# An audio-tower block on eight cores: the residual stream of a pair kept in one PSUM bank, key masks written from PSUM, and one pair's experts interleaved with the other pair's softmax

## The chip, the cores and the metric

The kernel runs on all 8 NeuronCores of one Trainium2 chip, each core on its own 16 of the 128 sequences. There is no traffic between cores. The metric is device time in microseconds (us) of the slowest core. Every core has a TensorE (PE, matrix products into PSUM), a VectorE (DVE), a ScalarE (ACT), a GpSimd (POOL) and a SyncE (SP, which only issues DMA here). PSUM is used as two tensors of four banks each, one per pair (below).

## What is computed

```
h = patches(x) @ tok_W.T + tok_b                       # 31 patches of 16 steps x 8 channels, width 192
n = layernorm(h)
q, k, v = split(n @ W_attn + b_attn)                   # 12 heads of 16
att = softmax(causal(q @ k.T / 4))                     # within one sequence
h = h + (att @ v) @ W_proj + b_proj
n = layernorm(h)
route_prob = softmax((n @ enc_w + enc_b) @ sw_w + sw_b) # 8 experts
e = argmax(route_prob)
out = h + max(route_prob) * (gelu(n @ w1[e] + b1[e]) @ w2[e] + b2[e])
```

All of it is float32 with a few exact 16-bit helpers (masks, marks, the identity).

## The kernel before

A sequence is padded to 32 rows, so four sequences fill the 128 partitions of a group. A core has four groups, taken as two pairs (p = 0, 1; g = 0, 1 is the group within the pair). Each pair owns four PSUM banks, `ba, bb, bc, bd` (`ps[p]`, 2 KB a row each). Nothing loops in hardware: every engine has one written-out queue of instructions, and semaphores order them between engines. An engine that waits holds up all that stands behind it in its queue, so the order of the calls at the end of each engine's block is what sets the schedule.

The stages of a pair, with their lines: `tokens` (L560, PE) and `embed` (L396, DVE) make h in SBUF; `row_stats`, `row_var` (L401 to L408, DVE), `rstd_of` (L245, POOL) and `centre` (L413, DVE) are a layer norm; `turn` (L567, L568, PE) and `turned` (L313, ACT) transpose it; `queries_keys` (L594 to L600, PE) makes all of k, then all of q, each from one part of 128 rows and one of 64; `add_bias` (L318, L319, ACT) brings them to SBUF. `keys` (L421, DVE, and for one slot of pair 1 L258, POOL) writes k four times, masked to one head in four each, so that one matmul gives four heads' scores. `scores_of` (L631, L641, PE) adds the causal mask and the scores in PSUM. Then the softmax: `less_top` (L437, L441), `exp_scores` (L354, ACT), `normalise` (L446 to L452), `turn_att` (L458), `even_clips` (L464, DVE) and `odd_clips` (L339, ACT). `attend` (L657), `y_turned` (L345) and `project` (L667, L671) lead to `residual` (L471, DVE). After the second norm come the `logits` (L680, L681, PE, from the transposed norm), `route` and `choose` (L475 to L492, DVE), `turn_marks` (L689), `marks` (L498), the experts' `first_product` (L697), `first_product_rest` (L702), `first_marks` (L710), `gelu` (L359), `second_bias` (L718) and `second_product` (L725), and `result` (L509) with the store.

All eight experts are computed for every row; what is not chosen is pushed to a large negative value before the gelu. `fold` (PE L613 to L621, DVE L428 to L430) precomputes the router's matrix, its bias, and one row that holds the value bias through `W_proj` plus `b_proj`; it stands in PE's queue between the tokens and pair 0's transpose, and waits for the transfers `router_rows`, `proj_w` and `later_rows`. `keep_awake` (L732) issues matmuls on zeros that nothing reads. PE's queue puts both pairs' attention first and then the experts of both pairs, which overlap each other:

## Time and profile before

| what | value |
|---|---|
| time, median of 3 runs | 64.62 us (64.24 to 64.80) |
| profiled execution, slowest core, span | 62.5 us (cores 60.7 to 62.5) |
| PE busy | 49.8 us, 80% |
| DVE busy | 29.8 us, 48% |
| POOL busy | 21.9 us, 35% |
| ACT busy | 18.0 us, 29% |
| DMA | 2.87 MB, nearly all in the first 13 us and the last 5 |

The busy share of PE counts the dummy matmuls too. Which engine bounds a stage has to be read by stage, from what the others wait for.

### The profile page before, as it was taken

To read this page: it belongs to the slowest core of one execution; us is meant where nothing else is said; L and a number is where in the kernel's file an instruction comes from. 1 tells how busy PE (TensorE), PEld (TensorE's weight loads), DVE (VectorE), ACT (ScalarE), POOL (GpSimd) and SP (SyncE) were. 2 spreads that over 40 slices of the span, in tenths; PEclk is the share of its full clock that TensorE was granted. 3 is DMA by queue.
4 is the path that set the end of the run, shared out by engine and by line. 5 is a ranking of instruction groups with operands and counts; after the bars stand their busy time and mean duration, and the time that the engine had idled before them with its cause. 6 is when DMAs were issued, how large, how long until landed. Compare 5 with 4: busy or idle time off the path is not lost.

```text
span 62.5 us, 1517 instructions; the slowest of 8 cores (60.7 to 62.5 us)
## 1 busy us (share of the span) xinstructions
PE 49.8 (80%) x522; PEld 31.7 (51%) x522; DVE 29.8 (48%) x99; ACT 18.0 (29%) x40; POOL 21.9 (35%) x32
## 2 busy tenths in 40 slices
PE   0989022999999899999378958289999999999920
PEld 0317021665354465465065617078855775887900
DVE  1006772060005349599998998305772340522220
ACT  0350000003003701843709990230003470272000
POOL 3677405969100000597600000400399089000000
PEclk9999999555579999999999999999999999999999
DMA  0498898200000000000000000000000000000311
GB/s 0 117 337 155 218 288 285 119 2 0 0 0 0 0 10 0 5 0 5 0 0 10 0 5 10 0 0 0 0 0 0 10 0 0 0 0 0 131 63 63
DMA packets 1816, 2.87 MB, mean 46 GB/s; under 512 B 208, under 2 KB 1424, under 8 KB 1808
## 3 DMA queue, kind: packets, MB, share of 16 engines
q1 hardware_dynamic: 1376, 1.97, 10.1%
q10 hardware_dynamic: 432, 0.80, 5.1%
q8 instruction: 4, 0.07, 0.5%
q14 instruction: 4, 0.03, 0.2%
HBM read 2.38 MB, written 0.39 MB: 44 GB/s over the span
## 4 chain that ended last, share of the span: by engine, by line
PE 47%; DVE 14%; issue 13%; DMA 12%; ACT 4%; SPq 3%; POOL 1%; DVEq 0%; ACTq 0%; POOLq 0%
DMA later<-later_rows 12%; PE ps L725 9%; PE ps L697 6%; PE ps L702 4%; PE ps L732 3%; PE ps L598 3%; PE ps L594 2%; PE ps L567 2%; ACT prob L354 2%; PE ps L680 2%; DVE scores L441 2%; PE ps L681 2%; DVE den L446 2%; PE ps L710 2%; DVE att_bd L464 2%
## 5 line engine op out<-in xcount | busy, mean ns | idle before, releaser
L732 PE MATMUL ps<-blank 128*128 128x512 bf16 x20 | 7.3, 506 | 1.6 <-DVE blank L390 1.6
L245 POOL TENSOR_TENSOR rstd<-var_eps,half 128x2 f32<-128x2 f32 x4 | 2.8, 706 | 16.1 <-DVE var_eps L408 16.1
L274 POOL TENSOR_TENSOR l_exp<-euler,l_diff 128x16 f32<-128x16 f32 x2 | 5.8, 2900 | 1.9 <-DVE l_diff L481 1.9
L725 PE MATMUL ps<-w_s,gT 128*128 128x192 f32 x32 | 6.0, 336 | 0.0
L421 DVE TENSOR_SCALAR k_bd<-k,first 128x384 f32<-128x384 f32 x7 | 2.8, 460 | 6.1 <-ACT k L319 6.1
L725 PEld LDWEIGHTS ps<-w_s,gT 128*128 128x128 f32 x32 | 5.1, 190 | 0.5 <-issue 0.5
L258 POOL TENSOR_SCALAR k_bd<-k,first 128x384 f32<-128x384 f32 x1 | 1.6, 1625 | 9.9 <-ACT k L319 9.9
L732 PEld LDWEIGHTS ps<-blank 128*128 128x128 bf16 x20 | 2.1, 119 | 4.3 <-issue 3.6
L657 PE MATMUL ps<-att_bd,v 64*32 64x64 f32 x192 | 2.4, 225 | 2.3 <-DVE att_bd L464 1.4
L313 ACT COPY xnT<-ps 128x512 f32<-128x512 f32 x2 | 1.2, 587 | 10.0 <-PE ps L568 10.0
L697 PE MATMUL ps<-x2T,w_s 128*128 128x256 f32 x16 | 4.0, 392 | 0.0
L509 DVE SCALAR_TENSOR_TENSOR o<-ps,p_top,h 128x192 f32<-128x192 f32 x4 | 1.7, 418 | 4.5 <-PE ps L725 4.5
L657 PEld LDWEIGHTS ps<-att_bd,v 64*32 64x32 f32 x192 | 2.1, 105 | 3.2 <-issue 3.2
L359 ACT ACTIVATE gT<-ps,first 128x256 f32<-128x256 f32 x8 | 3.1, 476 | 1.9 <-PE ps L710 1.9
L313 ACT COPY x2T<-ps 128x512 f32<-128x512 f32 x2 | 1.2, 587 | 7.1 <-PE ps L568 7.1
L598 PE MATMUL ps<-xnT,qkv_s 64*128 64x256 f32 x8 | 3.2, 484 | 0.0
L594 PE MATMUL ps<-xnT,qkv_s 128*128 128x256 f32 x8 | 3.2, 482 | 0.0
L697 PEld LDWEIGHTS ps<-x2T,w_s 128*128 128x128 f32 x16 | 2.9, 189 | 0.5 <-issue 0.2
L396 DVE TENSOR_TENSOR h<-ps,first 128x192 f32<-128x192 f32 x4 | 1.3, 356 | 3.8 <-PE ps L560 3.8
L318 ACT ACTIVATE k<-ps,first 128x256 f32<-128x256 f32 x2 | 1.0, 476 | 7.0 <-PE ps L600 7.0
L437 DVE TENSOR_REDUCE top<-ps 128x12 f32<-128x384 f32 x4 | 2.0, 548 | 1.9 <-PE ps L641 1.9
L613 PE MATMUL ps<-encoder 64*128 64x8 f32 x4 | 0.6, 251 | 2.8 <-DMA encoder<-router_rows 2.8
(105 smaller groups left out, 97.9 us busy)
## 6 DMA issues: line engine op xcount, KB each, us to landing
qkv_s<-qkv_w ACTq DMA_DIRECT2D x1, 576.0 KB, 7.8
w_s<-w SPq DMA_DIRECT2D x1, 512.0 KB, 8.5
w_s<-w SPq DMA_DIRECT2D x1, 384.0 KB, 9.0
xT<-x_t SPq DMA_DIRECT2D x2, 128.0 KB, 3.0
proj_s<-proj_w SPq DMA_DIRECT2D x1, 192.0 KB, 8.0
out<-o SPq DMA_DIRECT2D x1, 192.0 KB, 2.1
out<-o SPq DMA_DIRECT2D x2, 96.0 KB, 1.7
first<-first_rows ACTq DMA_DIRECT2D x1, 107.0 KB, 3.3
```

The costliest lines, as they stand in the source:

```text
L245: pool.tensor_tensor(rstd[p][:, k, :], var_eps[p][:, k, :], half[:], ALU.pow).then_inc(rs, 1)
L274: pool.tensor_tensor(l_exp[p][:], euler[:], l_diff[p][:], ALU.pow).then_inc(lexp_sb, 1)
L313: act.copy(dst[p][:], halves(b[p])).then_inc(done, 1)
L359: act.activation(gT[p][:, j, :], pre(p, j), ACT.Gelu, bias=b1[:, j:j + 1]).then_inc(g_sb, 1)
L421: mm = dve.tensor_scalar(k_bd[p][:, n, :], k[p][:], slot[:, n:n + 1], None, ALU.mult)
L594: pe.matmul(b[:, 0:PW], w[:, wa:wa + P], a, start=True, stop=False, skip_group_check=True)
L598: pe.matmul(b[:, 0:PW], w2[:, wa:wa + P], a2, start=False, stop=True, skip_group_check=True)
L657: mm = pe.matmul(b[j * TP:(j + 1) * TP, i * HALF:(i + 1) * HALF], v[p][rows, g, m, n].rearrange("p s d -> p (s d)"), att_bd[p][rows, unit( ...
L697: pe.matmul(pre(p, j), w1_s[:, j % 2, j * P:(j + 1) * P], x2T[p][:, j % 2, :], start=(j < 2), stop=False, skip_group_check=True)
L702: pe.matmul(pre(p, j), rest(j % 2, w1_s)[:, j * P:(j + 1) * P], rest(j % 2, x2T[p]), start=False, stop=False, skip_group_check=True)
L725: mm = pe.matmul(dst, gT[p][:, j, cols(g)], w2_s[:, j, :], start=False, stop=(n == NJ - 1), skip_group_check=True)
L732: pe.matmul(b, blank[:, 0:P], blank[:], start=True, stop=True, skip_group_check=True)
```

## The change

Eleven things are changed together.

1. **Residual in PSUM.** `stream(p)` is bank 0 of a pair, 2 x 200 columns: the two groups' 192 columns and 8 logits each. The token bias enters as a matmul of a row of ones with `tok_b` (`token_bias`), the tokens accumulate on it, and `project` accumulates on it too. The additions `embed`, `add_proj_b` and `residual` on DVE and POOL go; the norms read PSUM, and ACT copies the finished stream to SBUF once (`residual`).
2. **Logits in the same columns.** The router's matrix is centred (`router_mean`, `centre_router`) and folded into the projection and the token weights (`fold_weights`, `folds`, `token_logits`). `logits` goes; `route` scales 8 columns by the rstd instead.
3. **Fold.** It is cut in three: only its router part, which waits for a smaller `encoder`, stands ahead of pair 0's transpose. Nothing there waits for a projection or a later transfer. The transfers are split and reordered; `qkv_w` comes in two halves on two queues.
4. **Queries and keys** of a pair are interleaved, step by step, instead of k first and then q.
5. **Key masks of pair 0** are made by DVE straight from PSUM, bias and mask in one operation, eight of them; those of pair 1 by ACT (two slots) and POOL (two).
6. **Softmax by group** instead of by partition half; a third of the score matmuls is issued behind a wait of its own.
7. `attend`, `y_turned`, `project` and the second transpose work on one group at a time.
8. `y_turned` adds the value bias. It has two instructions a group.
9. The zeroing of v moves from POOL to DVE; POOL's causal mask is 32 columns wide instead of 384 and is made wide by the matmul's access pattern.
10. **Order.** Pair 0's residual, second norm, routing and experts stand among pair 1's softmax and attention, on PE, DVE and ACT.
11. The dummy matmuls have other counts and places.

The core of the diff:

```diff
+            def token_bias(p):
+                pe.wait_ge(ones_set, 1)
+                pe.wait_ge(load["bias"], 16)
+                pe.matmul(stream(p)[:, :, 0:D], ones[:], tok_b[:].unsqueeze(1).to_broadcast([1, 2, D]), start=True, stop=False,
+                          skip_group_check=True)
...
+            def keys_of_pair_0():
+                dve.wait_ge(load["first"], 16)
+                dve.wait_ge(k_ps, 1)
+                for n in range(SLOTS):
+                    dve.tensor_scalar(k_bd[0][:, n, 0:PW], ps[0][:, 1, 0:PW], qk_b[:, 0:1], slot[:, n:n + 1],
+                                      ALU.add, ALU.mult)
+                    mm = dve.tensor_scalar(k_bd[0][:, n, PW:], ps[0][:, 1, PW:PW + P], qk_b[:, 2:3], slot[:, n:n + 1],
+                                           ALU.add, ALU.mult)
+                mm.then_inc(kbd_sb[0], 1)
...
+            def first_keys_of_pair_1():
+                act.wait_ge(k_sb, 1)
+                act.activation(k_bd[1][:, 0, :], k[1][:], ACT.Copy, scale=slot[:, 0:1])
+                act.activation(k_bd[1][:, 1, :], k[1][:], ACT.Copy, scale=slot[:, 1:2]).then_inc(kbd_sb[1], 1)
...
+            def project(p, g):
+                pe.wait_ge(fold_sb, 1)
+                pe.wait_ge(yT_sb, 2 * p + g + 1)
+                pe.wait_ge(ones_rows[p], 1)
+                pe.matmul(stream(p)[:, g], yT[p][:, g, 0, :], proj_s[:, 0, :], start=False, stop=False, skip_group_check=True)
+                mm = pe.matmul(stream(p)[:, g], yT[p][0:YB, g, 1, :], proj_s[0:YB, 1, :], start=False, stop=True,
+                               skip_group_check=True)
...
             pe.wait_ge(blank_set, 1)
-            keep_awake(bc[0], 6)
-            tokens(0)
-            tokens(1)
-            fold()
-            pe.wait_ge(consts, 3)
-            turn(0, bb, xn, xn_sb, xnT_ps)
-            keep_awake(bc[0], 4)
+            keep_awake(ps[0][:, 2], 5)
+            for p in PAIRS:
+                token_bias(p)
+            for p in PAIRS:
+                tokens(p)
+            fold_router()
+            keep_awake(ps[0][:, 1], 6)
+            pe.wait_ge(ident_set, 1)
+            turn_rows(0)
+            router_mean()
             queries_keys(0)
```

What that does to the queues, in VectorE's first. The place is from pair 0's last softmax step to pair 0's second norm; the digit at the end of a name is the pair (x20 is x2 of pair 0). Before:

```order
L464 TENSOR_SCALAR att_bd0<-attT0,first 128x12x32 x2
L437 TENSOR_REDUCE top1<-ps1 128x12 x2
L441 TENSOR_TENSOR scores1<-ps1,top1 128x384 x2
L446 TENSOR_REDUCE den1<-prob1 128x12 x2
L449 RECIPROCAL rden1<-den1 128x12 x2
L452 TENSOR_TENSOR att1<-prob1,rden1 128x384 x2
L458 STREAM_TRANSPOSE attT1<-att1 128x384 x2
L464 TENSOR_SCALAR att_bd1<-attT1,first 128x12x32 x2
L471 TENSOR_TENSOR h0<-ps0,hb0 128x192 x2
L401 BN_STATS stats0<-h0 128x6 x2
```

The same place in the changed kernel:

```order
L489 TENSOR_REDUCE top1<-ps1 128x12 x2
L492 TENSOR_TENSOR scores1<-ps1,top1 128x384 x2
L430 BN_STATS stats0<-ps0 128x6 x2
L435 BN_AGGR mv0<-stats0 128x2 x2
L437 TENSOR_SCALAR var_eps0<-mv0 128x2
L498 TENSOR_REDUCE den1<-prob1 128x12 x2
L442 TENSOR_SCALAR x20<-h0,mv0,rstd0 128x192 x2
L522 SCALAR_TENSOR_TENSOR logit0<-h0,rstd0,route_b 128x8 x2
```

Pair 0's statistics, norm and routing have moved from behind pair 1's softmax into the middle of it, and pair 1's sums now stand behind a wait for pair 0's projection.

ScalarE's queue around pair 0's exponentials, before:

```order
L318 ACTIVATE k1<-ps1,first 128x256
L319 ACTIVATE k1<-ps1,first 128x128
L354 ACTIVATE prob0<-scores0 128x384 x2
L318 ACTIVATE q1<-ps1,first 128x256
L319 ACTIVATE q1<-ps1,first 128x128
L345 COPY yT0<-ps0 128x384
```

And there in the changed kernel:

```order
L324 ACTIVATE k1<-ps1,first 128x256
L325 ACTIVATE k1<-ps1,first 128x128
L333 ACTIVATE k_bd1<-k1,first 128x384
L334 ACTIVATE k_bd1<-k1,first 128x384
L349 ACTIVATE prob0<-scores0 128x384 x2
L324 ACTIVATE q1<-ps1,first 128x256
L325 ACTIVATE q1<-ps1,first 128x128
L359 COPY proj_s<-ps1 128x8
```

Two key masks of pair 1 now stand ahead of pair 0's exponentials, and the folded weights behind pair 1's queries.

TensorE's queue in its last part, before (from pair 0's expert products on):

```order
L697 MATMUL ps1<-x2T1,w1_s 128x256 x4
L702 MATMUL ps1<-x2T1,w1_s 128x256 x4
L689 MATMUL ps1<-ident_h,chosen1 24x128 x2
L718 MATMUL ps0<-b2_parts,chosenT0 128x192 x2
L725 MATMUL ps0<-w2_s,gT0 128x192 x4
L710 MATMUL ps1<-othersT1,off 128x256 x4
```

In the changed kernel (from pair 0's marks on):

```order
L777 MATMUL ps0<-othersT0,off 128x256 x4
L784 MATMUL ps0<-b2_parts,chosenT0 128x192 x2
L736 MATMUL ps1<-att_bd1,v1 32x64 x24
L791 MATMUL ps0<-w2_s,gT0 128x192 x4
L736 MATMUL ps1<-att_bd1,v1 32x64 x24
L746 MATMUL ps1<-proj_s,yT1 128x200
L747 MATMUL ps1<-proj_s,yT1 128x200
L797 MATMUL ps1<-blank 128x512 x2
L746 MATMUL ps1<-proj_s,yT1 128x200
L747 MATMUL ps1<-proj_s,yT1 128x200
L791 MATMUL ps0<-w2_s,gT0 128x192 x4
L797 MATMUL ps1<-blank 128x512 x6
```

Pair 0's second product used to share the end with pair 1's first product; it has moved among pair 1's attention and projection, and pair 1's expert stages now stand alone behind them.

## Rows read from the trace of the kernel before

**Rows 1.** The page: span, busy time, granted TensorE clock in 40 slices.

```profile
span 62.5 us, 1517 instructions; the slowest of 8 cores (60.7 to 62.5 us)
PE 49.8 (80%) x522; PEld 31.7 (51%) x522; DVE 29.8 (48%) x99; ACT 18.0 (29%) x40; POOL 21.9 (35%) x32
PEclk9999999555579999999999999999999999999999
```

**Rows 2.** Timeline, core 0: start, us, engine, line, names, [idle before, releaser].

```profile
1.60 2.72 PE L732 MATMUL ps<-blank 128*128 128x512 bf16 x6 [1.60 <-DVE blank L390]
4.57 1.54 PE L560 MATMUL ps<-tok_w_s,xT 128*128 128x192 f32 x8 [0.26 <-DMA tok_w_s<-tok_w]
8.04 0.67 DVE L413 TENSOR_SCALAR xn<-h,mv,rstd 128x192 f32<-128x192 f32 x2 [0.34 <-POOL rstd L245]
8.95 0.58 PE L613 MATMUL ps<-encoder 64*128 64x8 f32 x4 [2.83 <-DMA encoder<-router_rows]
11.04 0.93 PE L618 MATMUL ps<-proj_s,later 128*128 128x192 f32 x2 [1.29 <-DMA later<-later_rows]
15.44 1.06 PE L594 MATMUL ps<-xnT,qkv_s 128*128 128x256 f32 x2
19.48 1.41 DVE L421 TENSOR_SCALAR k_bd<-k,first 128x384 f32<-128x384 f32 x4 [5.38 <-ACT k L319]
```

**Rows 3.** Timeline of core 5: the tokens.

```profile
5.07 2.90 PE L560 MATMUL ps<-tok_w_s,xT 128*128 128x192 f32 x8 [0.74 <-DMA tok_w_s<-tok_w]
```

**Rows 4.** Chain that ended last, core 0: start, us, what.

```profile
18.53 0.63 PE ps L594 x2
19.53 0.63 PE ps L598 x2
42.71 0.32 PE ps L680 x2
49.79 1.92 PE ps L697 x8
51.71 1.06 PE ps L702 x8
```

**Rows 5.** Timeline, core 0: the softmax of both pairs and pair 0's second norm.

```profile
22.82 1.02 DVE L437 TENSOR_REDUCE top<-ps 128x12 f32<-128x384 f32 x2 [1.94 <-PE ps L641]
25.42 0.94 ACT L354 ACTIVATE prob<-scores 128x384 f32<-128x384 f32 x2
25.77 1.62 POOL L258 TENSOR_SCALAR k_bd<-k,first 128x384 f32<-128x384 f32 x1 [9.87 <-ACT k L319]
26.96 1.00 DVE L446 TENSOR_REDUCE den<-prob 128x12 f32<-128x384 f32 x2
29.28 1.04 PE L732 MATMUL ps<-blank 128*128 128x512 bf16 x4
31.37 1.01 DVE L437 TENSOR_REDUCE top<-ps 128x12 f32<-128x384 f32 x2
34.44 0.89 PE L667 MATMUL ps<-proj_s,yT 128*128 128x192 f32 x4 [0.21 <-ACT yT L345]
37.34 0.62 DVE L471 TENSOR_TENSOR h<-ps,hb 128x192 f32<-128x192 f32 x2
40.09 0.67 DVE L413 TENSOR_SCALAR x<-h,mv,rstd 128x192 f32<-128x192 f32 x2 [0.98 <-POOL rstd L245]
40.90 0.30 PE L567 MATMUL ps<-ident,x 128*128 128x128 f32 x1 [1.40 <-DVE x L413]
```

**Rows 6.** Timeline, core 0: pair 1's routing, first and last step, and the end.

```profile
49.35 0.17 DVE L475 TENSOR_TENSOR logit<-ps,route_b 128x16 f32<-128x16 f32 x1 [0.87 <-PE ps L681]
49.66 1.57 ACT L359 ACTIVATE gT<-ps,first 128x256 f32<-128x256 f32 x4 [0.73 <-PE ps L710]
50.73 0.21 DVE L492 TENSOR_TENSOR chosen<-cand,c_top 128x48 bf16<-128x48 f32 x1
56.98 2.87 PE L725 MATMUL ps<-w_s,gT 128*128 128x192 f32 x16
```

More of the change, by code:

```diff
@@ L96, in audio_tower @@
         b1 = first[:, B1:B1 + NJ]
-        proj_b = later[:, PROJ_B:PROJ_B + D]
-        v_b = later[:, V_B:V_B + 2]
-        sw_b = later[:, SW_B:SW_B + E]
-        encoder = sb("encoder", [R, ROUTER])
+        v_b = first[:, V_B:V_B + 2]
+        sw_b = first[:, SW_B:SW_B + E]
+        mean = first[:, MEAN:MEAN + 1]
+        encoder = sb("encoder", [R, ENCODER])
         enc_b = encoder[:, ENC_B:ENC_B + 1]
@@ new lines, in y_turned, with residual @@
+            def y_turned(p, g):
+                act.wait_ge(yT_ps, 2 * p + g + 1)
+                for i, rows in ((0, slice(0, P)), (1, slice(0, HALF))):
+                    mm = act.activation(yT[p][rows, g, i].rearrange("p (r t) -> p r t", r=2),
+                                        ps[p][rows, 1:3, i * HALF:(i + 1) * HALF], ACT.Identity, bias=v_b[rows, i:i + 1])
+                mm.then_inc(yT_sb, 1)
+            def residual(p):
+                act.wait_ge(bn2, 2 * p + 2)
+                act.copy(h[p][:], stream(p)).then_inc(h2_sb, 1)
@@ new lines, in less_top, with sums @@
+                for g in range(2):
+                    dve.wait_ge(sc_top, 2 * p + g + 1)
+                    dve.tensor_tensor(scores[p][:, units(g)], bank(p, g), wide(top[p][:, units(g)], TP),
+                                      ALU.subtract).then_inc(sc_sb, 1)
+            def sums(p):
+                for g in range(2):
+                    dve.wait_ge(pr_sb, 2 * p + g + 1)
+                    dve.tensor_reduce(den[p][:, units(g)], prob[p][:, units(g)], AX_X, ALU.add).then_inc(den_sb, 1)
@@ L527, in _ @@
             less_top(1)
+            second_norm_stats(0)
+            sums(1)
+            second_centre(0)
+            route(0)
+            choose(0)
             normalise(1)
+            marks(0)
             turn_att(1)
             even_clips(1)
[L531 to L541 removed]
+            route_prob(0)
+            second_norm_stats(1)
+            for g in range(2):
+                result(0, g)
+            second_centre(1)
             route(1)
@@ L544, in _ @@
             marks(1)
-            for p in PAIRS:
-                route_prob(p)
-            for p in PAIRS:
-                for g in range(2):
-                    result(p, g)
+            route_prob(1)
+            for g in range(2):
+                result(1, g)
         @block.tensor
@@ L610, in fold, with fold_router @@
+                for g in range(2):
+                    mm = pe.matmul(dst[:, g], rest(0, xnT[p])[:, cols(g)], rest(0, w), start=False, stop=True,
+                                   skip_group_check=True)
+                mm.then_inc(v_ps, 1)
+            def fold_router():
                 pe.wait_ge(load["router"], 16)
-                f = bc[1]
+                f = ps[1][:, 1]
                 for n in range(2):
@@ L750, in _ @@
-            attend(0)
-            values(1)
-            project(0)
-            keep_awake(bc[0], 4)
-            attend(1)
-            keep_awake(bc[0], 2)
-            turn(0, bd, x2, x2_sb, x2T_ps)
-            project(1)
-            logits(0)
+            keep_awake(ps[0][:, 3], 4)
+            attend(0, 0)
+            keep_awake(ps[0][:, 3], 3)
+            attend(0, 1)
+            project(0, 0)
+            keep_awake(ps[0][:, 3], 2)
+            project(0, 1)
+            keep_awake(ps[0][:, 3], 9)
@@ L759, in _ @@
+            turn_x2(0, 0)
+            turn_x2(0, 1)
             first_product(0)
-            first_product_rest(0, range(NJ // 2))
-            turn(1, bd, x2, x2_sb, x2T_ps)
-            first_product_rest(0, range(NJ // 2, NJ))
             turn_marks(0)
-            logits(1)
+            first_product_rest(0)
             first_marks(0)
+            second_bias(0)
+            attend(1, 0)
+            second_product(0, 0)
+            attend(1, 1)
+            project(1, 0)
+            keep_awake(ps[1][:, 3], 2)
@@ L815 @@
     first[:, B1:B1 + NJ] = b1.reshape(NJ, P).T
[L816 to L820 removed]
+    first[:, V_B] = b_attn[2 * D:2 * D + P]
+    first[0:HALF, V_B + 1] = b_attn[2 * D + P:]
+    first[:, SW_B:SW_B + E] = sw_b
+    first[:, MEAN] = 1.0 / D
+    router = np.zeros((R, ENCODER), np.float32)
     router[:, ENC_B] = enc_b
```

623 lines of the change are left out of this document (328 added, 295 removed).

## The prediction

> **What bounds the kernel now.** I read the page first: PE is busy 80% of 62.5 us, DVE 48%, and the granted clock drops to half in slices 8 to 11 [rows 1]. So neither engine is simply full, and the stages have to be taken one by one on the timeline.
>
> *Front, to 22.8 us.* Pair 0's normalised rows are being written at 8.04 and are done at 8.7, but nothing transposes them: PE stands in `fold`, first for `router_rows` (2.83 us idle), then for `later_rows` until 11.04, and then works at half rate; its queries and keys begin only at 15.44 [rows 2]. This is a wait by queue order. It brings DVE to pair 0's scores at 22.82 [rows 5]. Call that moment T0.
>
> *Middle, 22.8 to 40.8.* DVE is the bound: pair 0's sums at 26.96, pair 1's scores at 31.37 straight behind pair 0's softmax, and pair 0's residual at 37.34 straight behind pair 1's softmax, although PE began its projection at 34.44 [rows 5]. The norm ends at 40.76.
>
> *End, 40.9 to 59.9.* PE runs without a gap through the products, and its last block ends at 56.98 + 2.87 = 59.85 [rows 6]. Two pairs' experts overlap here, so the waits for gelus and marks of one are covered by the other. The remaining 2.65 us to the span's end are the last result and its store. They stay.
>
> **The change, costed as a path.** I follow the path from stage to stage, each as a length after T0, and compare the end of PE's last block with 59.85.
>
> *Stage 1, start to T0.* Five dummies end at 1.6 + 5 x 0.43 = 3.75 (six took 2.72 less a tail [rows 2]). The two bias matmuls (384 columns, contraction over one row) are not in the trace; between 0.48 us (four products of 256 columns in 1.92 [rows 4]) and 1.4 us (1.5 times that at half clock) each. I take 0.8: done at 5.3. Tokens took 1.54 on core 0 but 2.90 on core 5 [rows 2, 3], the early clock differing by core; I take 2.3: 7.6. The router fold is three matmuls of 8 columns, 0.32 each [rows 4], its encoder table half as large as before and asked for behind smaller ones: 8.55. Six dummies at 0.21 (four in 1.04 less a tail [rows 5]) to 0.43: 1.6, so 10.15. DVE has the first norm by then, since only its statistics wait for tokens that are 1 to 1.5 us later than before, and the residual's two additions (0.3 each, by the like pair at 37.34 [rows 5]) are gone. Transpose 0.5, first copy 0.4, mean 0.64 partly under it: `queries_keys(0)` starts at 11.25 rather than 15.44.
>
> Before, a large product of 0.63 with its halves took 1.00 at full clock (18.53 to 19.53), a tile twice that, two tiles 4.0 [rows 4]. A single 64-row product of 256 columns cost 0.63 there, but eight instructions of L702, four such products whose row halves alternate, took 1.06, 0.27 each [rows 4]. The new order alternates halves. 2 x 0.5 for the big ones, 0.75 for the halves, 0.55 + 0.4 for the rests: 2.8 for both, and k is then ready at the end rather than half-way. k at 14.05.
>
> DVE now masks from PSUM. Before, four masks of 384 columns from SBUF took 1.41 [rows 2]; PSUM sources ran at 0.31 for 192 columns (L471) and 0.50 for 384 (L437) [rows 5], so 256 and 128 columns are about 0.37 and 0.24, and eight operations 2.45. If PSUM were as fast as SBUF it would be 1.6. In exchange ACT's copy of k (about 0.8) is off this path. The Trainium skill (VectorE: DVE Perf Modes, Why PSUM operands drop a tier) says that a float32 operation with a PSUM operand runs at the single rate, which speaks against this edit; by it the sum keeps 2.45, by the SBUF row it would be 0.85 us less. The query copy is hidden under the masks, as are pair 1's transpose and pair 0's values (PE, 1.9 us). Then mask matmuls 0.35, scores 0.9, one wait between own and cross scores 0.15, hand-over 0.1: **T0 = 18.1, 4.7 us earlier.** Bounds: 17.4 with warm tokens and dummies, 19.6 with all of them at half rate.
>
> *Stage 2, T0 to pair 1's scores on DVE.* Before 8.55 (22.82 to 31.37). Now k of pair 1 is ready at 2.8; ACT copies it (0.75), makes two masks (384 columns, 0.47 each by the exponentials [rows 5]; I take 1.15 with the wait) and only then starts pair 0's exponentials: 4.85, sums on DVE at 5.4 instead of 4.14. This is late and new. `keys(1)`, 1.41 before, has left DVE, which is why the pair-0 softmax ends at 9.9. PE in the meantime: fold 1.9 (six of 0.32), values 1.4 (four of 192 columns, eight took 2.87 [rows 6]). ACT: exponentials to 5.9, q 0.8, three tiny copies 0.7, so the folded weights at 7.4; token logits 4 x 0.32 = 1.3, mask and scores 1.5: pair 1's scores at **10.3**. POOL's two masks (2 x 1.62 [rows 5]) end at 6.9 and are hidden. So 1.75 us of the 4.7 go back.
>
> *Stage 3, to pair 0's first product.* PE: dummies 0.85, attend half 0.55, ACT's two-part copy 0.8, attend 0.55, project 0.9, dummies 0.4, project 0.9, with hand-overs 5.1, so the stream is ready at 15.4. DVE is done with pair 1's `less_top` at 12.4 and idles 3 us with pair 1's sums queued behind the wait. From residual to normalised rows took 2.8 before (37.96 to 40.76 [rows 5]); with pair 1's sums inside and one addition less it ends at 18.4; transposes and copies: first product at **19.35**.
>
> *Stage 4, to pair 1's stream.* First product 1.95, marks, rest 1.06, mask 0.55: 22.9. DVE runs routing (49.35 to 50.94 for pair 1 [rows 6], so 1.6, 1.8 with the second scaling), `normalise(1)` 1.5 (the softmax from 26.96 to 31.37 less sums, turn and clips at 1.0 each [rows 5]), marks, then turn and clips to 24.0. ACT must do pair 0's four gelus (1.57 [rows 6]) before pair 1's odd clips, so `attend(1, 0)` waits until 25.0, about 1.5 us of PE idle. Attend, pair 0's second product half (1.5), attend, project, dummies, project: **29.95**.
>
> *Stage 5, to the last product.* The norm 2.8, covered by pair 0's other half and six dummies (1.5 + 1.3); transpose and copy 0.9; first product 1.95; marks 0.2; rest 1.06; mask 0.55; bias 0.27; two dummies 0.43; second product 2.85 [rows 6]. Sum 11.05, **T0 + 41.0 = 59.1**. Nothing of pair 0 is left to fill the waits here, but there are few: the gelus (1.6) trail the mask by less than bias, dummies and product.
>
> *Sum.* -4.7 + 1.75 on the way to pair 1's scores, the rest shorter or longer as above: 59.1 against 59.85, -0.75 us. 62.5 becomes 61.75 in the profiled execution. The median of the runs is 2.12 above that span; I carry that over: **63.8 us**, 1.2% less.
>
> **Rivals.**
> *A. The early clock holds (better).* If PE, which no longer idles 2.8 + 1.3 us in front, is at full clock from the tokens on, T0 is 17.4 (-0.7), and if masks from PSUM cost only the 1.6 us of the SBUF rate, 0.85 more comes off the path: 62.2. For it: in core 0 the clock fell only after that idling [rows 1, 2]. Against: core 5 ran slow from the start [rows 3].
> *B. No overlap in the new queries and keys (slower).* The one place is `queries_keys`. If the alternation gives nothing, each costs 4.0 instead of 2.8, k is 1.2 later, and both calls are on the path: +2.4 - 0.75 gives 66.2. It decides from 3.2 us a call on (2 x 0.4 eats the gain). Against it: L702. For it: two of four steps write different banks, which L702 does too, but in fewer switches.
> *C. Pair 1's experts alone at the end (slower).* The exposed chain after pair 1's stream is longer than 11.05, since hand-overs of 0.1 to 0.3 that were covered are not; at +2 us 65.8. From +0.75 on the gain is gone.
> *D. It does not do what it says.* Pair 0's experts are interleaved, but the front's gain is eaten by DVE waiting at `stats0` and by ACT's key masks: within 0.6 us of 64.62.
> *E. The clock falls in the new waits (slower).* Stage 4 has a PE wait of 1.5 us and the norms of both pairs leave PE with dummies alone. If that halves the clock for the products that follow, pair 1's last 2.85 us of products and the 1.5 before them would double: 63.8 + 4.3 = 68.1. Against it: an idle stretch of 1.40 us did not lower it before [rows 1, 5]; the fall came with 2.83 and 1.29 us idle close together [rows 1, 2]. The Trainium skill (TensorE: Matmul & The Clock Gate, HAM oscillation) describes the same mechanism, idle gaps between groups of products that send the array back to the half clock each time.
>
> **How the numbers follow.** Forecast 0.38 (own range 63.0 to 64.6); A 0.20; B 0.10; C 0.13; D 0.14; E 0.05. A change of about 1% is what a measurement of this kernel can tell from none. Faster by more than 1% (below 63.97) takes A and 0.30 of the forecast: 0.50. Same: D, 0.08 of the forecast and 0.03 of C: 0.25. Slower: B, E and 0.10 of C: 0.25. The range takes A's far side and C, and leaves out most of B and E: 61.8 to 65.9.
>
> **What would show it.** PE's first large query product at 11 to 11.5; k ready 2.8 us later; DVE's first top reduction at 17.4 to 19.6; pair 0's sums 5.4 after it; pair 1's tops at 10.3; the idle time of about 3 us before `stats0` from PSUM; an attention wait of 1.5 us on ACT's clips of pair 1; 11 us from the last projection to the last product. A T0 above 19 makes the forecast wrong, and so does a half clock after it.

## The result and the profile after

| | before | changed |
|---|---|---|
| time, median (lowest to highest) | 64.68 us (64.24 to 64.80) | 73.23 us (72.97 to 73.43) |
| ratio, 95% interval | | 1.133 (1.126 to 1.141): slower |
| span of the profiled core | 62.5 us | 70.9 us |
| T0 on core 0 | 22.82 | 23.30 |
| end of PE's last block, core 0 | 59.85 | 68.50 |
| T0 to that end | 37.03 | 45.20 |

The forecast was 63.8 us (61.8 to 65.9). The kernel is 13% slower, well outside the range and on the other side.

The time is that of the slowest core, and in some executions one or two cores of the eight run for several microseconds at half clock while the others do not, so I give beside the time the median of the core spans over all executions of a run ("median core": 62.2 to 62.5 us for the kernel before, 70.3 for the changed one). The kernel before, run again beside the runs below, took 65.2 to 65.4 us and not 64.7, so a run's ratio says more than its time against this table.

The page of the changed kernel (core 6), beside [rows 1]:

```profile
span 70.9 us, 1616 instructions; the slowest of 8 cores (67.7 to 71.2 us)
PE 58.9 (83%) x549; PEld 39.1 (55%) x549; DVE 29.5 (42%) x96; ACT 21.0 (30%) x55; POOL 18.4 (26%) x32
PEclk9999999999999999985699999996555899999999
```

DVE and POOL do less than before, PE is busy 9 us longer for 27 more instructions, and two dips of the granted clock stand in the last row, in the middle and late; before there was one, in the front. A granted clock of 0.50 is the lower of its two levels (1.2 GHz), 1.00 the upper (2.4 GHz). Part of PE's extra time is therefore the same work at half rate.

The front of core 0, beside [rows 2], with start and duration in us:

```profile
3.83 2.92 PE L606 MATMUL ps<-tok_b,ones 1*128 1x384 f32 x4
6.69 2.93 PE L613 MATMUL ps<-tok_w_s,xT 128*128 128x192 f32 x8
10.93 2.74 PE L797 MATMUL ps<-blank 128*128 128x512 bf16 x6
15.13 1.10 PE L642 MATMUL ps<-xnT,qkv_s 128*128 128x256 f32 x4
17.38 0.45 PE L653 MATMUL ps<-xnT,qkv_s 64*64 64x128 f32 x8
17.94 0.54 DVE L464 TENSOR_SCALAR k_bd<-ps,first 128x256 f32<-128x256 f32 x1 [2.51 <-PE ps L653]
20.71 0.41 DVE L466 TENSOR_SCALAR k_bd<-ps,first 128x128 f32<-128x128 f32 x1
23.30 1.02 DVE L489 TENSOR_REDUCE top<-ps 128x12 f32<-128x384 f32 x2 [2.18 <-PE ps L720]
```

The wait in `fold` is gone, and PE has hardly a gap before the queries and keys. Yet these start at 15.13 against 15.44 before, since all that stands ahead of them runs at half rate: tokens take 2.93, where core 0 took 1.54 before, and six dummies take 2.74. Tokens take 2.93 on all eight cores. Before, they took 1.54 on core 0, 1.96 on core 7, 2.49 on core 2 and 2.77 to 2.90 on the other five, so the rate of core 0 was the exception there already.

### The profile page after: what moved, and what is told of

Read it like the earlier page. It is cut to its first block, busy times and chain, and to the rows that moved or that the text cites. A ratio compares the mean times of both kernels' runs of the same rounds, so it can differ in the third digit from the quotient of the medians.

```text
span 70.9 us, 1616 instructions; the slowest of 8 cores (67.7 to 71.2 us)
## 1 busy us (share of the span) xinstructions
PE 58.9 (83%) x549; PEld 39.1 (55%) x549; DVE 29.5 (42%) x96; ACT 21.0 (30%) x55; POOL 18.4 (26%) x32
## 4 chain that ended last, share of the span: by engine, by line
PE 69%; DVE 10%; ACT 8%; issue 6%; POOL 2%; DVEq 0%; ACTq 0%; POOLq 0%
PE ps L797 12%; PE ps L791 8%; PE ps L765 6%; PE ps L736 5%; PE ps L613 4%; PE ps L606 4%; PE ps L746 3%; PE ps L642 3%; PE ps L770 3%; DVE k_bd L464 3%; PE ps L713 2%; PE ps L747 2%; POOL rstd L255 2%; DVE k_bd L466 2%; DVE stats L430 2%
## 5 line engine op out<-in xcount | busy, mean ns | idle before, releaser
L797 PE MATMUL ps<-blank 128*128 128x512 bf16 x39 | 13.1, 475 | 1.6 <-DVE blank L423 1.6
L430 DVE BATCH_NORM_STATS2 stats<-ps 128x6 f32<-128x192 f32 x8 | 2.5, 357 | 19.0 <-PE ps L747 13.6
L797 PEld LDWEIGHTS ps<-blank 128*128 128x128 bf16 x39 | 3.9, 111 | 6.4 <-issue 4.6
L791 PE MATMUL ps<-w_s,gT 128*128 128x192 f32 x32 | 7.3, 386 | 0.0
L791 PEld LDWEIGHTS ps<-w_s,gT 128*128 128x128 f32 x32 | 6.2, 224 | 0.6 <-issue 0.4
L736 PE MATMUL ps<-att_bd,v 64*32 64x64 f32 x192 | 3.9, 281 | 2.5 <-ACT att_bd L353 1.9
L366 ACT ACTIVATE yT<-ps,first 128x128 f32<-128x128 f32 (+1 forms) x8 | 2.6, 360 | 8.4 <-PE ps L736 8.4
L498 DVE TENSOR_REDUCE den<-prob 128x12 f32<-128x384 f32 x4 | 2.2, 553 | 3.1 <-ACT prob L349 3.1
L464 DVE TENSOR_SCALAR k_bd<-ps,first 128x256 f32<-128x256 f32 x4 | 2.1, 535 | 2.6 <-PE ps L653 2.6
L613 PEld LDWEIGHTS ps<-tok_w_s,xT 128*128 128x128 f32 x8 | 2.4, 330 | 1.1 <-issue 1.1
L613 PE MATMUL ps<-tok_w_s,xT 128*128 128x192 f32 x8 | 2.9, 547 | 0.0
L606 PE MATMUL ps<-tok_b,ones 1*128 1x384 f32 x4 | 2.9, 882 | 0.0
```

The source lines that it names most:

```text
L366: mm = act.activation(yT[p][rows, g, i].rearrange("p (r t) -> p r t", r=2), ps[p][rows, 1:3, i * HALF:(i + 1) * HALF], ACT.Identity, bias= ...
L430: dve.bn_stats(stats[p][:, k, g, :], stream(p)[:, g, 0:D]).then_inc(bn, 1)
L464: dve.tensor_scalar(k_bd[0][:, n, 0:PW], ps[0][:, 1, 0:PW], qk_b[:, 0:1], slot[:, n:n + 1], ALU.add, ALU.mult)
L606: pe.matmul(stream(p)[:, :, 0:D], ones[:], tok_b[:].unsqueeze(1).to_broadcast([1, 2, D]), start=True, stop=False, skip_group_check=True)
L613: mm = pe.matmul(stream(p)[:, g, 0:D], xT[:, cols(2 * p + g)], tok_w_s[:], start=False, stop=False, skip_group_check=True)
L736: mm = pe.matmul(ps[p][j * TP:(j + 1) * TP, 1 + r, i * HALF:(i + 1) * HALF], v[p][rows, g, m, n].rearrange("p s d -> p (s d)"), att_bd[p][ ...
```

## Where the time went after T0

PE's middle and late stretches on core 0. First DVE's waits and the end, then PE, then windows of PE alone (stretch, length, busy time with its instructions, granted clock, DMA share, GB/s).

```profile
32.74 1.02 DVE L489 TENSOR_REDUCE top<-ps 128x12 f32<-128x384 f32 x2 [0.39 <-PE ps L720]
39.55 0.63 DVE L430 BATCH_NORM_STATS2 stats<-ps 128x6 f32<-128x192 f32 x2 [4.86 <-PE ps L747]
65.58 2.92 PE L791 MATMUL ps<-w_s,gT 128*128 128x192 f32 x16
```

```profile
29.59 1.03 PE L620 MATMUL ps<-tok_r,xT 128*128 128x8 f32 x8 [0.79 <-ACT tok_r L361]
32.51 1.89 PE L797 MATMUL ps<-blank 128*128 128x512 bf16 x4
39.28 2.11 PE L797 MATMUL ps<-blank 128*128 128x512 bf16 x9
49.52 1.10 PE L736 MATMUL ps<-att_bd,v 64*32 64x64 f32 x48 [1.93 <-ACT att_bd L353]
50.56 2.93 PE L791 MATMUL ps<-w_s,gT 128*128 128x192 f32 x8
56.95 1.46 PE L791 MATMUL ps<-w_s,gT 128*128 128x192 f32 x8
```

```profile
33.00:36.00 3.00, 3.00 (x55) 0.63 0.00 0
48.00:51.00 3.00, 1.48 (x49) 0.65 0.00 0
51.00:54.00 3.00, 3.00 (x47) 0.50 0.02 5
```

The products of L791 are the clearest gauge: eight take 2.93 at 50.56, right behind PE's wait of 1.93 us on ACT's clips (the wait that the prediction had at 1.5), and eight take 1.46 at 56.95; the last sixteen, 2.92 at 65.58, are at full rate again. Four dummies at 32.51 take 1.89, where nine at 39.28 take 2.11. All eight cores are at half clock somewhere between 31 and 37 us, and cores 0, 1 and 6 a second time near 49 to 56. On cores 2, 3, 4 and 7 the clock fell already at 20 to 22 us, ahead of T0. Core 7 stayed low from 20 to 36.5 us; it has the lowest clock and the longest span, though its T0 of 21.39 is the earliest of all:

```profile
core 0: 71.1 us, clock 0.928
core 7: 71.2 us, clock 0.879
```

So there were two questions: why the front stays slow, and what of the 8.2 us more after T0 is clock and what is order. I read the answers on core 0's path and on the median core.

## Experiments

Theories: (1) the front is slow because of the two bias matmuls, either by their own length, or (1a) since PE stays at half rate behind them; (2) reading the keys from PSUM makes DVE late; (3) experts of pair 0 ahead of pair 1's attention cost more than they hide; (4) the half clock after PE's new waits is the main loss. The rival to each is that its part is harmless. In the diffs `...` marks lines left out.

**The bias rows.** Two kernels leave the token bias out of the computation: one without its matmuls, one with seven more dummies in their place.

```diff
-            keep_awake(ps[0][:, 2], 5)
-            for p in PAIRS:
-                token_bias(p)
+            keep_awake(ps[0][:, 2], 12)
```

(The first keeps 5 there.)

> The changed kernel without its two token bias matmuls (it leaves the token bias out of the result). Theory 1, the front is late by these matmuls and by the half clock behind them: they took 2.92 us at half rate, so DVE's first top reduction (T0, 21.4 to 25.4 us over the cores of the changed kernel) comes at least 2.9 us earlier on every core, 18.5 to 22.5, and the time falls from 73.2 to 70.0 or below. Theory 2, the front is hidden by something else (the norm on DVE and POOL, the weight transfers): T0 moves by less than 1 us and the time stays above 72.2.

> As e1_no_bias_rows, and the 2.9 us of the bias matmuls are filled with seven more 128-row dummy matmuls (the token bias is left out of the result). It tells apart what the bias matmuls cost as length and as a cause of the half clock. Theory 1a, the array stays at the half clock because these matmuls do little: tokens start at about 6.7 us as before, but at full rate (1.5 us instead of 2.9), and so do the fold and dummies behind them; T0 is 3 to 6 us earlier than in the changed kernel, time 68 to 70.5. Theory 1b, only the length counts: tokens at half rate (2.9), T0 as in the changed kernel within 1 us, time 72.5 to 74.

Measured: 72.53 us (71.63 to 74.64, median core 69.2) without them, 71.79 us (70.08 to 73.45, median core 68.0) with dummies. Core 0 of the first and then of the second:

```profile
5.92 2.90 PE L615 MATMUL ps<-tok_w_s,xT 128*128 128x192 f32 x8 [2.02 <-DMA tok_w_s<-tok_w]
```

```profile
1.61 5.28 PE L799 MATMUL ps<-blank 128*128 128x512 bf16 x12 [1.61 <-DVE blank L423]
6.68 1.58 PE L615 MATMUL ps<-tok_w_s,xT 128*128 128x192 f32 x8
8.96 1.47 PE L799 MATMUL ps<-blank 128*128 128x512 bf16 x6
12.15 1.10 PE L644 MATMUL ps<-xnT,qkv_s 128*128 128x256 f32 x4
```

Leaving the matmuls out gives little: PE then waits 2.02 us for `tok_w`, tokens stay at 2.90, and T0 is 19.5 to 24.5 us over the cores (24.49 on core 0, later than the 23.30 with the matmuls), where at least 2.9 us less on every core was expected. Dummies in the same place, which end at about the same time (6.89 against 6.75), make tokens 1.58 and the next dummies 1.47, and the large products start at 12.15 instead of 15.13. Tokens take 1.46 to 1.86 on all eight cores, and T0 is 20.2 to 21.2, against 21.4 to 25.4. So it is not the length of the bias matmuls but what PE did in those 3 us: behind float32 products with one row of contraction it stayed at half rate, as it did behind the wait, and behind the dummies it did not. Theory 1a holds in the trace, and explains 3 us of the front. The dummies differ from the bias matmuls in type (bf16) and in columns (512) as well as in rows, and no run separates these. The time missed the 68 to 70.5 expected: every core still had its half-clock stretches behind T0 (42.5 to 45.1 us from T0 to the end).

**Experts last.** The order of before (attention and projection of both pairs, then the experts of both together) on all four engines, with everything else of the change kept.

```diff
             project(0, 1)
-            keep_awake(ps[0][:, 3], 9)
+            keep_awake(ps[0][:, 3], 4)
+            attend(1, 0)
+            keep_awake(ps[0][:, 3], 3)
+            attend(1, 1)
+            keep_awake(ps[0][:, 3], 2)
+            project(1, 0)
             turn_x2(0, 0)
             turn_x2(0, 1)
+            project(1, 1)
...
-            attend(1, 0)
-            second_product(0, 0)
-            attend(1, 1)
-            project(1, 0)
...
```

> The changed kernel with the order of before from pair 1's softmax on: DVE, ACT, POOL and PE take both pairs' attention first and the experts of both pairs together at the end (dummy matmuls adapted). Theory A, the new order costs: with pair 1's experts alone at the end 11.3 us pass from its stream to the last product, and DVE idles 4 us ahead of pair 0's statistics; with the old order the stretch from pair 1's top reduction to the last product is about the 28.5 us of before instead of 32.3 to 35.8, and the time falls from 73.2 to 67.5 to 70. Theory B, the order is neutral and the loss lies in the front and the clock: 72.5 to 74.5.

Measured: 71.96 us, ratio to before 1.113 (1.098 to 1.128), median core 69.3. The time lies between the ranges of the two theories. So the new order by itself is at most a small part, or something else stands in the way of the old one. It does: from pair 1's tops to pair 0's statistics it is now 9.3 us, because pair 1's exponentials sit behind the copies of y on ACT (core 5):

```profile
35.14 0.73 ACT L366 ACTIVATE yT<-ps,first 128x128 f32<-128x128 f32 x2 [3.00 <-PE ps L733]
37.60 0.93 ACT L349 ACTIVATE prob<-scores 128x384 f32<-128x384 f32 x2
```

**Experts last, exponentials first.** The same, with ACT's exponentials of each pair ahead of the copies.

```diff
-            keys_of_pair_1()
-            first_keys_of_pair_1()
             exp_scores(0, 0)
             exp_scores(0, 1)
+            keys_of_pair_1()
+            first_keys_of_pair_1()
...
-            for g in range(2):
-                y_turned(0, g)
             exp_scores(1, 0)
             exp_scores(1, 1)
+            for g in range(2):
+                y_turned(0, g)
```

> e3_experts_last with one more thing undone, ACT's order: pair 0's exponentials ahead of pair 1's keys, and pair 1's exponentials ahead of pair 0's two y copies, which wait for the attention. In e3 9.4 us passed from pair 1's top reduction to pair 0's second statistics (6.5 before). Theory A, this is ACT's order: 6.0 to 6.8 us now, and pair 0's sums 4.2 us after its tops instead of 5.0; the time falls by 3 us from e3's ratio of 1.113 to about 1.07. Theory B, ACT is waited for elsewhere: ratio 1.10 or more.

Measured: 72.98 us in the median, ratio 1.119 (1.113 to 1.126), but 67.87 us in the profiled execution, median core 65.5. In the four executions of 73.0 us one or two cores had a span of 71.4 at clock 0.83 while the others had 63 to 66; the ratio rests on these, and 67.87 is 1.04 times its own before of 65.27. In the profiled one, T0 to pair 1's tops is 8.64, as before (8.55), tops to pair 0's statistics 6.3 (6.0 to 6.8 was expected), and tops to the end 29.7. The expected ratio of 1.07 did not come. The typical core gains almost 4 us against the run above; the time does not, because of the one core that falls.

**Keys from SBUF.** ACT copies pair 0's keys, and DVE makes four masks of 384 columns instead of eight operations from PSUM.

```diff
-                    dve.tensor_scalar(k_bd[0][:, n, 0:PW], ps[0][:, 1, 0:PW], qk_b[:, 0:1], slot[:, n:n + 1],
-                                      ALU.add, ALU.mult)
-                    mm = dve.tensor_scalar(k_bd[0][:, n, PW:], ps[0][:, 1, PW:PW + P], qk_b[:, 2:3], slot[:, n:n + 1],
-                                           ALU.add, ALU.mult)
+                    mm = dve.tensor_scalar(k_bd[0][:, n, :], k[0][:], slot[:, n:n + 1], None, ALU.mult)
```

> The changed kernel with pair 0's key masks made as before: ACT copies k with its bias, DVE masks 384 columns four times from SBUF. In the changed kernel the eight operations from PSUM took 3.2 us. Theory A, the PSUM masks are no gain: ACT 0.8 plus DVE 1.5 us give 2.3, pair 0's tops come up to 0.8 us earlier, the query copy, behind the key copy on ACT, ends 1.7 us after the products and is hidden; time 72.0 to 73.0. Theory B, the direct way saves: time 73.7 to 74.5.

Measured: 74.31 us (72.73 to 74.98), median core 69.4. On core 0 the products start at 15.13 as in the changed kernel, so the rest compares directly:

```profile
18.77 1.41 DVE L465 TENSOR_SCALAR k_bd<-k,first 128x384 f32<-128x384 f32 x4 [3.41 <-ACT k L325]
22.35 1.02 DVE L487 TENSOR_REDUCE top<-ps 128x12 f32<-128x384 f32 x2 [2.18 <-PE ps L718]
```

T0 is 22.35 instead of 23.30. Even with ACT's copy ahead of them the masks are done 0.95 us sooner (20.18 against 21.12), so the way from PSUM costs 0.95 us. Its eight operations take 3.2 us in all (17.94 to 21.12), where 2.45 was predicted. The Trainium skill (VectorE: DVE Perf Modes, Why PSUM operands drop a tier) says that an operand in PSUM keeps a float32 operation at the single rate. The rows agree in sign: four operations from SBUF took 1.41. They are half as many, so a part of the 3.2 can be the number of operations. The time missed the 72.0 to 73.0 expected and did not follow the 0.95 us. From T0 to the end it was 43.6 to 46.5 us over the cores, and the first large products took 2.07 on five cores (half rate), against one in the changed kernel. No run ties these clock differences to the edit.

**Filling PE's waits.** Dummies in three places where PE waited: ahead of pair 0's scores, of the token logits and of pair 1's attention.

```diff
+                if p == 0:
+                    pe.wait_ge(router_sb, 1)
+                    keep_awake(ps[1][:, 1], 6)
                 pe.wait_ge(q_sb, p + 1)
...
+            pe.wait_ge(v_sb, 1)
+            keep_awake(ps[0][:, 3], 5)
             for p in PAIRS:
...
+            pe.wait_ge(v_sb, 2)
+            keep_awake(ps[1][:, 3], 9)
             attend(1, 0)
```

> The changed kernel with dummy matmuls in three waits of PE: 6 ahead of pair 0's scores (PE idled 1.35 us there), 5 ahead of the token logits (0.8 us), 9 ahead of pair 1's first attention half (1.9 us). Theory D, the half clock between 19 and 24, 31 and 34, and 49 and 56 us comes from these idle stretches: the granted clock stays 1.00 from 15 us on, the stretch from pair 1's top reduction to the last product is 32.3 us on every core (31.9 to 35.8 in the changed kernel) and the time falls from 73.2 to 70 or 71. Theory N, it comes from the narrow matmuls themselves (32 columns of weights, 8 columns of data): the dips stay where they are and the time is 73 to 75.

Measured: 70.91 us (70.77 to 71.87), ratio 1.087 (1.079 to 1.094), median core 67.15. The granted clock of core 0 and the rows that answer to the ones above:

```profile
33.00:36.00 3.00, 2.41 (x101) 1.00 0.01 3
48.00:51.00 3.00, 3.00 (x105) 1.00 0.02 5
51.00:54.00 3.00, 2.94 (x28) 1.00 0.00 0
```

```profile
23.30 1.02 DVE L489 TENSOR_REDUCE top<-ps 128x12 f32<-128x384 f32 x2 [2.18 <-PE ps L723]
32.68 1.02 DVE L489 TENSOR_REDUCE top<-ps 128x12 f32<-128x384 f32 x2 [0.32 <-PE ps L723]
38.23 0.63 DVE L430 BATCH_NORM_STATS2 stats<-ps 128x6 f32<-128x192 f32 x2 [3.61 <-PE ps L750]
48.93 1.56 PE L794 MATMUL ps<-w_s,gT 128*128 128x192 f32 x8
61.66 2.92 PE L794 MATMUL ps<-w_s,gT 128*128 128x192 f32 x16
```

With 20 dummies more, nothing removed and the same T0, the end moves from 68.50 to 64.58. The eight products that took 2.93 take 1.56. This is the cleanest result of the study: 3.9 us of core 0 are half clock behind T0 that the dummies removed, as expected. The Trainium skill (TensorE: Matmul & The Clock Gate, HAM oscillation) tells of idle gaps between groups of matmuls that send the array back to the half clock. The rows agree for the late dip of core 0, which began during the wait of 1.93 us; the middle one began at about 32, 2 us behind the wait of 0.79. The dummies fill the waits and also stand among the narrow products, so this run does not tell which of the two counted; two later runs show a fall without any wait. From T0 to the end every core now needs 41.3 us, and so the front decides which core is last: core 2 reaches T0 at 25.28 and has a span of 69.2, core 1 reaches it at 21.19 and has 65.1.

**Both repairs.** Dummies for the bias (left out as above) and the three fills.

> The changed kernel with both clock remedies: the bias matmuls as 128-row dummies (e2; the token bias is left out of the result) and the waits filled (e5). It measures what is left of the change once TensorE holds its full clock from the tokens on. From e2's T0 of 20.2 to 21.2, e5's 9.4 us to pair 1's tops and 31.9 to 32.0 us from there to the last product, the last product ends at 61.5 to 62.6 on every core, 2 to 3 us later than in the kernel before, although T0 is 2 us earlier: time 66.5 to 68.5. If more than the clock and this path is at work, above 69; if the clock was all, below 65.

Measured: 69.41 us (66.08 to 70.50), median core 64.1. The profiled execution took 66.08, with all eight spans between 63.2 and 64.5; T0 is 19.3 to 20.6. The front of core 0 and pair 0's tops:

```profile
5.96 1.46 PE L615 MATMUL ps<-tok_w_s,xT 128*128 128x192 f32 x8
20.61 1.02 DVE L489 TENSOR_REDUCE top<-ps 128x12 f32<-128x384 f32 x2 [2.18 <-PE ps L725]
58.96 2.92 PE L796 MATMUL ps<-w_s,gT 128*128 128x192 f32 x16
```

T0 is 2.69 us earlier than in the run above and the end 2.70 earlier: the two repairs add up, and the path from T0 to the end is again 41.3 us. What is left, 66.1 against 65.2 of the kernel before on the same chip, is neither the front nor the clock (and this run leaves the token bias out). Expected was 66.5 to 68.5. In three of the five executions one or two cores fell to 0.925 to 0.95 in the mean and took 67.8 to 68.9.

**Order and fills together.** Experts last and exponentials first, with the first two of the three fills (the third place does not exist in that order).

> e6 with dummy matmuls in the waits ahead of pair 0's scores and the token logits. In e6 the profiled execution ended its last product at 63.7 us at the latest, but four of five executions took 73.0 against its 67.9. Theory D, the others had half-clock stretches (two of them fit, e5's fill took them away): all executions within 1 us, 66.5 to 68.5, some cores still slower between 50 and 53 us. Theory N, not the clock: again 73.

Measured: 70.18 us (68.56 to 71.21), ratio 1.063 (1.047 to 1.079), median core 64.8 against 67.15 with the fills alone. Core 0:

```profile
23.02 1.02 DVE L487 TENSOR_REDUCE top<-ps 128x12 f32<-128x384 f32 x2 [2.18 <-PE ps L720]
38.70 0.63 DVE L428 BATCH_NORM_STATS2 stats<-ps 128x6 f32<-128x192 f32 x2 [0.23 <-PE ps L747]
59.12 2.87 PE L791 MATMUL ps<-w_s,gT 128*128 128x192 f32 x16
```

From T0 to the end of the last block (61.99) it is 39.0 us instead of 41.3. So experts between the two attentions, with ACT's order that goes with them, cost 2.3 us. The cost lies behind pair 0's statistics: up to them the changed order is the quicker one (14.9 against 15.7 us from T0), from them to the end it is 3.1 us longer (26.4 against 23.3). I did not separate it further. The fills have a length of their own here: from T0 to pair 1's tops it is 9.38 us with them and was 8.64 without. The expectation, all executions within 1 us at 66.5 to 68.5, missed. The page of core 2 shows the one that fell (span 69.7 us); the others have 64.6 to 65.0, except core 4 with 67.0 at full clock and a T0 of 25.39:

```profile
PEclk9999999999999999999999999999996555899999
```

**All of it.** The bias matmuls behind the tokens, so that the computation is whole, ten dummies in front, and the run above.

```diff
             for p in PAIRS:
-                token_bias(p)
-            for p in PAIRS:
                 tokens(p)
+                token_bias(p)
```

> The changed kernel with what the runs point to: bias matmuls behind the tokens and ten dummies in front, exponentials first on ACT, both experts last, dummies in the waits ahead of the scores and of the token logits. All of the computation is there. Theory: T0 20 to 21 (21.4 to 25.4 in the changed kernel), then 8.6 us to pair 1's tops and 29 us to the last product: time 63 to 65, about the time of before. If the changed kernel's loss lay elsewhere: above 68.

Measured: 71.06 us (68.07 to 72.76), median core 64.15. Single cores again fell: in the four executions the slowest core had 66.5 to 71.2 at clock 0.85 to 0.90. T0 was 20.0 to 22.5, and from T0 to the end it was 39.0 us on six cores of the profiled execution, 40.4 and 43.5 on the two that fell. Expected was 63 to 65; it does not reach the kernel before.

The two cores with T0 at 22.5 are of use. Core 3, with the window of 9 to 12 us as above:

```profile
10.38 2.74 PE L796 MATMUL ps<-blank 128*128 128x512 bf16 x6
9.00:12.00 3.00, 3.00 (x12) 0.65 0.98 303
```

Its tokens had come to full rate (four in 1.14, then four in 0.92). Then, behind bias matmuls and fold and with no wait of PE, the clock fell and the six dummies took 2.74, where core 0 took 1.47. A busy PE is thus not sure of its clock in this front. In the two kernels with dummies in place of the bias matmuls no core's six dummies took longer than 1.47.

## The kernel before, with the repaired front alone

The part of the change that the prediction rested on is that nothing stands between pair 0's rows and its queries. That can be had without the rest. In the kernel before, `fold` goes behind pair 1's transpose on PE (behind the key masks on DVE) and six dummies take its place.

```diff
             centre(1, 0, h, xn, rs1, xn_sb)
             keys(0)
+            fold()
...
-            fold()
+            keep_awake(bc[0], 6)
...
             turn(1, bb, xn, xn_sb, xnT_ps)
+            fold()
             scores_of(0)
```

> The kernel before with one change, the fold moved behind pair 1's transpose on PE (and behind the key masks on DVE) and six dummy matmuls in its place. It measures alone what taking the wait for later transfers from the front is worth. Theory A, the 4 us between pair 0's normalised rows (8.7) and its transpose (12.8) are on the path: the first large query product at 11 to 12 instead of 15.4, T0 at 18.5 to 20 instead of 22.8, time 61.0 to 62.5. Theory B, the query weights (landing at 9.8) or the half clock take it back: 63.5 to 65.

> e7 with one more part of the change alone, queries and keys of a pair interleaved step by step. In the changed kernel both tiles together took 2.6 us where they took 4.0 before. k comes 0.6 us later than now, q 1.4 us earlier; pair 0's scores wait for the key masks, which then end 0.6 us later, and for q, 1.4 us earlier. In e7 the scores waited for q by about 0.1 us. Theory A: T0 0.2 to 0.6 us later, pair 1's k 0.6 later too, time 62.3 to 63.3. Theory B, the 1.4 us are worth it: 61.0 to 62.0.

> e11 with more dummy matmuls in three waits of PE (9 for 4 ahead of pair 0's attention, 8 for 4 ahead of pair 1's, 7 for 2 ahead of pair 0's second transpose), none long enough to delay what follows. In e7 one core of eight fell to 0.74 and 0.69 of the clock between 45 and 51 us and ended 1.3 us after the others. Theory D: no core falls, time 0.5 to 1.3 us below e11's. Theory N: the same within 0.3.

The second kernel also takes the changed order of the queries' and keys' products, the third adds dummies there (9, 8 and 7 for 4, 4 and 2). Measured:

| kernel | us (lowest to highest) | ratio to before | median core |
|---|---|---|---|
| fold later | 62.28 (61.58 to 67.26) | 0.952 (0.943 to 0.960) | 59.5 |
| and new key order | 61.60 (60.80 to 62.05) | 0.945 (0.929 to 0.961) | 58.6 |
| and more dummies | 61.65 (60.92 to 62.30) | | 57.8 |

Core 0 of the first and of the second, beside [rows 2] and [rows 5]:

```profile
12.00 0.67 PE L594 MATMUL ps<-xnT,qkv_s 128*128 128x256 f32 x2 [1.94 <-DMA qkv_s<-qkv_w]
12.97 0.70 PE L598 MATMUL ps<-xnT,qkv_s 64*128 64x256 f32 x2
13.60 0.44 PE L600 MATMUL ps<-xnT,qkv_s 64*64 64x128 f32 x4
19.84 1.02 DVE L437 TENSOR_REDUCE top<-ps 128x12 f32<-128x384 f32 x2 [0.81 <-PE ps L641]
```

```profile
11.04 1.10 PE L593 MATMUL ps<-xnT,qkv_s 128*128 128x256 f32 x4
12.66 0.70 PE L600 MATMUL ps<-xnT,qkv_s 64*128 64x256 f32 x4
13.29 0.45 PE L604 MATMUL ps<-xnT,qkv_s 64*64 64x128 f32 x8
17.55 1.02 DVE L437 TENSOR_REDUCE top<-ps 128x12 f32<-128x384 f32 x2 [0.80 <-PE ps L645]
```

The products start at 12.00 and 11.04 instead of 15.44, on some cores now behind the weights' arrival (1.94 us on core 0 of the first, none on core 0 of the second). From there to T0 it is 7.84 us in the old order of products and 6.51 in the new: both tiles take 2.7 (11.04 to 13.74) instead of 4.0. The largest part of it are the products of 64 rows and 256 columns: one took 0.63 (12.97 to 13.60), and two that alternate between the row halves take the same 0.63 together (12.66 to 13.29). Of the two expectations the second came: k is later, but T0 is not; the scores wait for the queries too, which is the likely reason. T0 is 5.3 us earlier than in the kernel before; 0.65 goes back between the tops of the two pairs (9.19 us, against 8.54 in the first kernel), and 3.6 reach the time (65.21 of the kernel before on the same chip to 61.60). The additional dummies lower the median core by 0.8 us, but not the time, which was expected 0.5 to 1.3 us lower. Single cores still fell, such as core 2 of the third at 46 us. PE had run there without a wait since 36.7 us, partly on products of 8 columns. The row gives the stretch, its length, the busy time of PE, weight loads, DVE, ACT and POOL, and then the granted clock, 0.65:

```profile
45.00:48.00 3.00, 3.00 (x12) 2.29 (x12) 1.16 (x7) 1.57 (x4) 1.87 (x1) 0.65 0.02 5
```

## Why the prediction was wrong, step by step

The sum was T0 + 41.0 = 59.1. Its second part held where the clock held: 41.3 on all cores with the fills. Two things failed: the clock of the front, and the clock behind T0.

| step | predicted | changed kernel, core 0 | |
|---|---|---|---|
| large products start | 11.25 | 15.13 | **failed**, +3.9 |
| both tiles of queries and keys | 2.8 | 2.7 | held; rival B refuted |
| eight masks from PSUM | 2.45 | 3.2 | undersized by 0.7 |
| last mask to T0 | 1.6 | 2.18 | undersized by 0.6 |
| T0 | 18.1 (17.4 to 19.6) | 23.30 (21.4 to 25.4 over the cores) | +5.2 |
| T0 to pair 1's tops | 10.3 | 9.44 | oversized by 0.9 |
| wait of DVE before `stats0` | 3 | 4.86; 3.61 with fills | undersized |
| wait of PE for pair 1's clips | 1.5 | 1.93 | near |
| pair 1's stream to the end | 11.05 | 11.4 | held; rival C refuted |
| T0 to the end | 41.0 | 45.2; 41.3 with fills | +0.3, and +3.9 of half clock |

1. *Stage 1, "I take 0.8" and "I take 2.3".* The bias matmuls took 1.46 each, just above the upper bound of 1.4, tokens 2.93, the six dummies 2.74 instead of 1.6. These were sized one by one, each between its rates, as if their rates were independent. They are not: bias matmuls, tokens and the fold ran at the low rate together, on all eight cores. With dummies in place of the one-row matmuls tokens and dummies ran at the full rate, and the start came to 12.15. The 2.3 for the tokens lay between two cores of the kernel before, and five of its cores had 2.77 to 2.90. Even the upper bound of 19.6, "all of them at half rate", was too low, since it kept the low prices of the transposes and hand-overs and of the masks.

2. *Rival E, with a chance of 0.05, is what came behind T0.* Its mechanism was stated for the second attention, and there it came with 1.93 us of idle time. But it came also at the scores and token logits of pair 1, behind a wait of 0.79 us among narrow products, and on four cores already at pair 0's scores, behind a wait of 1.35 us that the prediction did not list. I had set an idle stretch of 1.40 us against it [rows 5]. One stretch at one place was no bound for others. The price of 4.3 us is near the 3.9 of core 0, but by luck: 2.85 of it were pair 1's last products, which ran at full rate (2.92 at 65.58), and only the 1.5 before them doubled (2.93 at 50.56). Over the cores T0 to the end was 42.4 to 47.1 us, 1 to 6 us above the 41.3.

3. *The order was priced rightly, and the trade was poor.* Rival C, a longer chain behind pair 1's stream, did not come: 57.11 to 68.50 is 11.4 us against 11.05. With the clock held, the new order costs 2.3 us against the old one. It was in the sum: before, T0 to the end took 37.0, and 41.0 was forecast. So the prediction accepted a certain loss of 4 us after T0, in exchange for a gain of 4.7 us ahead of it that hung on the early clock. The trace of before already had this clock at two levels ([rows 2, 3]: tokens 1.54 and 2.90). A small difference of two large terms, one of them uncertain by 3 us, cannot carry a chance of 0.50 for "faster", nor a range of 4 us.

The budget of core 0, then: +0.5 at T0 (-2.2 with dummies in place of the bias matmuls), +3.9 of half clock after it, and +4.3 of order and other work (41.3 against 37.0), of which 2.3 vanish with the old order. 0.5 + 3.9 + 4.3 = 8.7, which is 68.50 - 59.85.

What stays open: why one core of eight falls to half clock in one execution and not in the next, with the same program. The fills removed the dips that all cores shared, but not these. On core 2 of the last table's third kernel it came with no wait of PE in the 9 us before, and in the front of the combined kernel on core 3 with none either, so idle time is not the only thing that counts. And of the 2 us that the old order leaves (39.0 against 37.0), 0.8 lie ahead of pair 1's tops, where the fills alone made 0.7, and 1.1 behind them (29.6 against 28.5). For these no run took anything out alone; the wider transposes may be a share.

## What to carry to other kernels

Price a chain of products at the start of a kernel under one clock for all of it, once at either level, and read from the durations of like products which level each core had: here 3 us of one-row matmuls left T0 3 us later than dummies of the same length did. When a change weaves two stages together, list each wait that it gives TensorE and put dummies into it first. And before taking a large change for its front, try the front alone: moving `fold` and six dummies made this kernel 4.8% faster, the whole change 13% slower.

## What the runs showed of the hardware that was not expected

- Matmuls with one row of contraction (384 columns, float32, 1.46 us each in this front) kept PE busy for 2.92 us, and the eight token products behind them took 2.93; behind seven 128-row bf16 dummies of about the same total length they took 1.58 (1.46 to 1.86 on all cores of two runs). With the bias matmuls behind the tokens and ten dummies in front, four token products took 0.81 to 1.15, and each bias matmul behind them 0.91.
- The row of the granted clock reads 1.00 from 3 to 15 us on core 0 while those products run at half rate. Durations of like products (2.93 or 1.46 for the same eight) tell the rate there, that row does not.
- Products of 64 rows overlap when they alternate between the row halves: two of 256 columns took 0.63 us, where one took 0.63. Both tiles took 2.7 us instead of 4.0.
- In single executions a single core runs at half clock for some microseconds. A kernel whose median core is at 65.5 has a time of 73.0 for it. A change that lowers the median core by 4 us can leave the time as it was. It happened behind waits of PE (2.17 us) and with PE busy for 9 us before it.
